# Opening loads put in order of need, the chain ahead of step 0 rewritten, and the row chain moved into the same step

## The edit

Loads: Wv, Wo, x of batch 0, the two halves of Wg1, x of batch 1 and Wg2 are on the SP queue in this order; the ACT queue has cols, row and consts. The weights lie in memory as they lie in a partition (one run of 2 KB instead of two of 1 KB). The index and the dimension numbers travel in cols. The permutation is one matrix of 128 columns inside consts instead of four (256 KB of their own); consts grows from 203 to 333 columns.

Ahead of step 0: the small products have 8 moving columns instead of 128, the sum of attn stands before the transposes of x, the copy to `lane_r` moves from POOL to ACT, one of the two evacuations of batch 0 moves from ACT to DVE, and the split of Wg1 (`wg_hi`, `wg_lo`) stands before the rows' split. Step 0: one product makes `all_rows`, and POOL makes the four `ln_rhs` from it by four masks; before, four products and two copies on DVE made them.

Row chain: the variance of batch `s - 1` stands at the head of step `s` on DVE, ACT does the last squares before its first tile, and the rows of batch `s - 1` are transposed and copied at the end of step `s` rather than in step `s + 1`, whose brackets come right after its first gate.

```diff
-            sp.dma_start(wv_sb[:], wvT.rearrange("(k p) e -> p k e", p=P)).then_inc(s_wv, 16)
-            sp.dma_start(consts_sb[:], consts).then_inc(s_consts, 16)
-            sp.dma_start(wo_sb[:], woT.rearrange("(k p) e -> p k e", p=P)).then_inc(s_wo, 16)
+            sp.dma_start(wv_sb[:].rearrange("p k e -> p (k e)"), wv).then_inc(s_wv, 16)
+            sp.dma_start(wo_sb[:].rearrange("p k e -> p (k e)"), wo).then_inc(s_wo, 16)
             sp.dma_start(x_sb[:, 0], x_v[0]).then_inc(x_loaded[0], 16)
-            sp.dma_start(wg_x[:, :, 0:D], wg1T[0:D].rearrange("(k p) e -> p k e", p=P)).then_inc(s_wgx, 16)
+            sp.dma_start(wg_a[:].rearrange("p k e -> p (k e)"), wga).then_inc(s_wga, 16)
+            sp.dma_start(wg_x[:, :, 0:D], wgx.rearrange("p (k e) -> p k e", k=KB)).then_inc(s_wgx, 16)
             sp.dma_start(x_sb[:, 1], x_v[1]).then_inc(x_loaded[1], 16)
+            sp.dma_start(wg2_sb[:], wg2.to_broadcast([P, D])).then_inc(s_wg2, 16)
...
-            pool.wait_ge(s_consts, 16)
-            pool.tensor_copy(lane_r[:], consts_sb[:, K_LANE:K_LANE + BATCH].unsqueeze(2).to_broadcast([P, BATCH, P])).then_inc(lane_ready, 1)
-            pool.wait_ge(lane_ready, 1)
...
                 if has(s, -1):
-                    if s < SLOTS:
-                        pool.wait_ge(xg_gain_ready, BATCH // 2 if s else 1)
+                    pool.wait_ge(xg_gain_ready, (s + 1) // 2 + 1)
                     scaled_x(s + 1, o, ((s + 1) // SLOTS + 1) * 16)
+                if s == 0:
+                    pool.wait_ge(s_consts, 16)
+                    pool.wait_ge(all_rows_ready, 1)
+                    for i in range(TILES):
+                        pool.tensor_scalar(ln_rhs[:, i], all_rows[:], consts_sb[:, K_TILE + i:K_TILE + i + 1], None, ALU.mult).then_inc(ln_rhs_ready, 1)
...
             act.dma_start(cols_sb[:], cols).then_inc(s_cols, 16)
-            act.dma_start(index_sb[:], index).then_inc(s_index, 16)
             act.dma_start(row_sb[:], row).then_inc(s_row, 16)
-            act.dma_start(wg_a[:], wg1T[D:2 * D].rearrange("(k p) e -> p k e", p=P)).then_inc(s_wga, 16)
-            act.dma_start(wg2_sb[:], wg2.to_broadcast([P, D])).then_inc(s_wg2, 16)
-            act.dma_start(perm_sb[:], perm.rearrange("p (i n) -> p i n", i=TILES)).then_inc(s_perm, 16)
+            act.dma_start(consts_sb[:], consts).then_inc(s_consts, 16)
...
+            act.wait_ge(s_consts, 16)
+            nc.scalar.activation(lane_r[:], consts_sb[:, K_LANE:K_LANE + BATCH].unsqueeze(2).to_broadcast([P, BATCH, P]), ACT.Copy).then_inc(lane_ready, 1)
+            nc.scalar.activation(perm_r[:], consts_sb[:, K_PERM:K_TILE], ACT.Copy).then_inc(perm_ready, 1)
             act.wait_ge(gain_ready, 1)
-            for k in range(KB):
-                evacuate(0, k, xT[:, 0, k])
+            evacuate(0, 0, xT[:, 0, 0])
             act.wait_ge(half_ready, 1)
-            act.wait_ge(s_perm, 16)
-            nc.scalar.activation(perm_r[:], perm_sb[:], ACT.Copy).then_inc(perm_ready, 1)
+            act.wait_ge(first_k1_ready, 1)
+            act.wait_ge(s_wgx, 16)
+            act.wait_ge(cov_ready, 1)
+            nc.scalar.activation(wg_hi[:], wg_x[:, 0], ACT.Copy).then_inc(wg_hi_ready, 1)
...
-                behind, done = has(s, 1), has(s, 2)
+                behind = has(s, 1)
                 first = s == 0
                 o = (u + 1) % SLOTS
+                if s <= LAST:
+                    if behind:
+                        square(2, s - 1, o)
+                        tanh()
+                        square(3, s - 1, o)
+                    tile(0)
                 if s < LAST:
-                    tile(0)
+                    evacuate(s + 1, 0, xT[:, o, 0])
+                    act.wait_ge(xT_ready, (s + 1) * KB)
+                    nc.scalar.activation(xT_hi[:, o], xT[:, o, 0], ACT.Copy).then_inc(xT_hi_ready, 1)
+                    tile(1)
+                    evacuate(s + 1, 1, xT[:, o, 1])
+                    tile(2)
                     if first:
-
-                        act.wait_ge(s_wgx, 16)
-                        act.wait_ge(cov_ready, 1)
-                        nc.scalar.activation(wg_hi[:], wg_x[:, 0], ACT.Copy).then_inc(wg_hi_ready, 1)
-                    if done:
-                        rows_high()
+                        act.wait_ge(all_rows_psum, 1)
+                        nc.scalar.activation(all_rows[:], e_bank[1][:, 0:D], ACT.Copy).then_inc(all_rows_ready, 1)
+                    tile(3)
                     if behind:
-                        tanh()
-                        square(2, s - 1, o)
-                        square(3, s - 1, o)
-                    tile(1)
-                    evacuate(s + 1, 0, xT[:, o, 0])
-                    act.wait_ge(xT_ready, (s + 1) * KB + 1)
-                    nc.scalar.activation(xT_hi[:, o], xT[:, o, 0], ACT.Copy).then_inc(xT_hi_ready, 1)
-                    tile(2)
-                    evacuate(s + 1, 1, xT[:, o, 1])
-                    tile(3)
+                        rows_high(s - 1)
                     square(0, s, u)
                     square(1, s, u)
                 elif s == LAST:
-                    tanh()
-                    square(2, s - 1, o)
-                    rows_high()
-                    tile(0)
-                    square(3, s - 1, o)
                     tile(1)
                     tile(2)
                     square(0, s, u)
                     square(1, s, u)
+                    rows_high(s - 1)
                     tile(3)
                 elif s == LAST + 1:
                     square(2, LAST, o)
                     square(3, LAST, o)
                     tanh()
-                    rows_high()
                 else:
                     scaled_last(PAIR)
-                    rows_high()
+                    rows_high(LAST)
...
+            dve.wait_ge(xT_psum, KB)
+            nc.vector.tensor_scalar(xT[:, 0, 1], turn[1][:], gain[:, 1, 0:1], None, ALU.mult).then_inc(first_k1_ready, 1)
...
+            dve.wait_ge(wg_hi_ready, 1)
+            nc.vector.tensor_tensor(wg_lo[:], wg_x[:, 0], wg_hi[:].bitcast(f32), ALU.subtract).then_inc(wg_lo_ready, 1)
...
+                def variance():
+
                     var_terms()
                     var_square()
                     var_sum()
                     var_scale()
                     var_done()
-                    rows_split()
+
+                behind, done = has(s, 1), has(s, 2)
+                first = s == 0
+
+                if s <= LAST:
+                    if behind:
+                        logit(3, s - 1, o)
+                    if done:
+                        rows_split(s - 2)
+                    if first:
+                        dve.wait_ge(s_wg2, 16)
+                    if behind:
+                        variance()
+                    logit(0)
+                    if first:
+                        x_gains(0)
+                    if s == 1:
+                        x_gains(2)
+                    if done:
+                        combine(0)
+                        combine(1)
+                    logit(1)
+                    if done:
+                        combine(2)
+                        combine(3)
+                    if s < LAST:
+                        low_part()
+                    if first:
+                        x_gains(1)
+                    if s == 1:
+                        x_gains(3)
+                    logit(2)
+                    if s == LAST:
+                        rows_split(s - 1)
+                elif s == LAST + 1:
+                    logit(3, LAST, o)
                     combine(0)
                     combine(1)
+                    variance()
                     combine(2)
+                    combine(3)
                 else:
-                    combine(3, s - 3, o)
-                    rows_split()
+                    rows_split(LAST)
...
-                    last = mm(e_bank[1][:, e * P:(e + 1) * P], wv_sb[:, k, e * P:(e + 1) * P], cond_wide[:, k],
+                    last = mm(e_bank[1][:, e * BATCH:(e + 1) * BATCH], wv_sb[:, k, e * P:(e + 1) * P], cond[:, k],
...
+            pe.wait_ge(s_row, 16)
+            mm(h_bank[1][:, 0:D], lane_ones, bg1_row, start=True, stop=False)
...
+            pe.wait_ge(a_lanes_ready, 1)
+            pe.wait_ge(cleared, 2)
+            for k in range(KB):
+                last = mm(e_bank[1][:, 0:BATCH], ones[:], a_lanes[:, k, 0:BATCH], start=(k == 0), stop=(k == KB - 1))
+            last.then_inc(a_sum_ready, 1)
+
+            pe.wait_ge(s_consts, 16)
...
+                pe.wait_ge(perm_ready, 1)
+                pe.wait_ge(ss_a_ready, 1)
+                mm(e_bank[1][:, 0:D], perm_r[:], row_parts[:], start=True, stop=True).then_inc(all_rows_psum, 1)
+
+            def x_gains(n):
+
                 pe.wait_ge(row_parts_ready, 1)
-                pe.wait_ge(perm_ready, 1)
-                pe.wait_ge(xg_gain_ready, 1)
-                for i in range(TILES):
```

(160 more changed lines are left out.)

40 lines of the change are left out of this document (12 added, 28 removed).

## The computation

```python
mask = (noise < 0.8)                      # noise is cond_1024, (8, 256)
# a row of the mask that is all zero gets a one at fallback_idx
x = x + mask[:, None, :] * x              # x is (8, 512, 256)
# second layer, on the new x
v = memory @ Wv.T + bv                    # memory is cond_1024
attn = v @ Wo.T + bo
attn_b = broadcast attn over the tokens
h1 = gelu(concat([x, attn_b], -1) @ Wg1.T + bg1)
g = sigmoid(h1 @ Wg2.T + bg2)
fused = g * attn_b + (1.0 - g) * x
x = x + (fused - mean(fused)) * rsqrt(var(fused) + 1e-5) * gamma + beta
```

## Where the time went without the edit

| | before |
|---|---|
| median of three runs | 77.8 us |
| the profiled execution's own time | 78.88 us |
| its span in the profile | 77.0 us |
| busy: PE / DVE / ACT / POOL | 65.5 / 51.3 / 49.6 / 39.5 us |
| moved by DMA | 10.04 MB |
| loads of 256 KB, issue to landing: Wv, Wo, Wg1 (attn half), Wg1 (x half), perm | 3.1, 5.5, 5.8, 8.5, 8.5 us |

### One profiled run, no edit

How to read it: one execution, slowest core, us unless ns; L and a number is a source line. 1 busy time by engine, 2 the same in 40 slices (tenths; PEclk the granted TensorE clock), 3 DMA queues, 4 the chain that set the end, 5 groups by cost and what they waited for, 6 DMA issues and landing times.

```text
span 77.0 us, 1550 instructions
## 1 busy us (share of the span) xinstructions
PE 65.5 (85%) x469; PEld 58.5 (76%) x469; DVE 51.3 (67%) x205; ACT 49.6 (64%) x174; POOL 39.5 (51%) x79
## 2 busy tenths in 40 slices
PE   4992499995999569999999999999999999947820
PEld 4982388883899369998998999899899899747610
DVE  0184015699989992797499199479749959956630
ACT  0070063448459928998799699699879994951430
POOL 7250000059902969839919946973990922728000
PEclk9999999999999999999999999999999999999998
DMA  0989894000044034005901930960520240060535
GB/s 4 240 248 317 272 363 187 0 0 9 0 111 166 0 104 168 4 0 202 334 17 70 339 136 0 294 251 0 209 77 0 83 194 4 0 273 0 207 128 211
DMA packets 4410, 10.04 MB, mean 131 GB/s; under 512 B 689, under 2 KB 1970, under 8 KB 4402
## 3 DMA queue, kind: packets, MB, share of 16 engines
q1 hardware_dynamic: 3408, 9.02, 33.2%
q10 hardware_dynamic: 994, 0.94, 3.9%
HBM read 5.76 MB, written 4.19 MB: 129 GB/s over the span
## 4 chain that ended last, share of the span: by engine, by line
DVE 34%; PE 32%; ACT 13%; DMA 9%; issue 5%; SPq 2%; ACTq 0%
PE bank L808 15%; DVE xg L572 11%; DMA x_sb<-in_x 9%; DVE junk_v L549 7%; ACT junk_a L389 6%; DVE xT_lo L556 4%; DVE gsa L594 3%; DVE wg_lo L629 3%; PE bank L855 3%; PE bank L832 2%; ACT lhs_hi L401 2%; PE bank L815 2%; PE bank L726 2%; PE bank L696 1%; ACT stat L382 1%
## 5 line engine op out<-in xcount | busy, mean ns | idle before, releaser
L296 POOL TENSOR_TENSOR xg<-x_sb,xg_gain 128x1024 f32<-128x1024 f32 x8 | 19.1, 2395 | 14.5 <-DVE xg_gain L562 14.5
L808 PE MATMUL bank<-wg_x,xT 128*128 128x266 f32 x72 | 22.2, 399 | 2.8 <-DVE z L549 2.5
L808 PEld LDWEIGHTS bank<-wg_x,xT 128*128 128x128 f32 x72 | 11.3, 190 | 4.9 <-DVE z L549 4.5
L389 ACT ACTIVATE junk_a<-bank,stat 128x256 f32<-128x256 f32 x32 | 14.9, 472 | 0.0
L309 POOL TENSOR_TENSOR rs<-ve,minus_half 128x4 f32<-128x4 f32 x8 | 8.3, 1038 | 12.2 <-DVE ve L610 12.2
L367 ACT ACTIVATE xT<-bank,gain 128x512 f32<-128x512 f32 x16 | 10.9, 686 | 5.1 <-PE bank L726 5.1
L572 DVE SCALAR_TENSOR_TENSOR xg<-xg,pt,bank 128x256 f32<-128x256 f32 x30 | 13.3, 476 | 1.2 <-PE bank L855 1.2
L549 DVE CUSTOM_DVE_ANT_0 junk_v<-bank,wg_sb 128x256 f32<-128x256 f32 x32 | 13.0, 418 | 0.7 <-ACT bank L383 0.7
L808 PE MATMUL bank<-wg_hi,xT_hi 128*128 128x266 f32 x28 | 13.5, 482 | 0.0
L382 ACT ACTIVATE stat<-bank 128x9 f32<-128x9 f32 x32 | 5.8, 180 | 11.1 <-PE bank L815 11.0
L383 ACT ACTIVATE bank<-bank 128x256 f32<-128x256 f32 x32 | 12.4, 386 | 0.0
(11 more groups left out here) (99 smaller groups left out, 112.2 us busy)
## 6 DMA issues: line engine op xcount, KB each, us to landing
x_sb<-in_x SPq DMA_DIRECT2D x8, 512.0 KB, 3.9
out<-xg SPq DMA_DIRECT2D x6, 512.0 KB, 2.9
out<-xg SPq DMA_DIRECT2D x3, 256.0 KB, 2.0
wv_sb<-in_wvT SPq DMA_DIRECT2D x1, 256.0 KB, 3.1
wo_sb<-in_woT SPq DMA_DIRECT2D x1, 256.0 KB, 5.5
wg_a<-in_wg1T ACTq DMA_DIRECT2D x1, 256.0 KB, 5.8
wg_x<-in_wg1T SPq DMA_DIRECT2D x1, 256.0 KB, 8.5
perm_sb<-in_perm ACTq DMA_DIRECT2D x1, 256.0 KB, 8.5
```

Of the source, the lines that this page charges most:

```text
L296: pool.tensor_tensor(xg[:, b], x_sb[:, x_slot(b, u)], xg_gain[:, b:b + 1].to_broadcast([P, TILES, D]), ALU.mult).then_inc(xg_ready, 1)
L389: nc.scalar.activation(junk_a[:, u, i], e_pair(b, u, i // 2)[:, (i % 2) * D:(i % 2 + 1) * D], ACT.Square, bias=stat[:, u, i, BATCH:BATCH + ...
L808: mm(h_bank[i % 2][:, 0:GATE_COLS], x1, w, start=(n == 0), stop=False)
```

## Expected

It took the end to hang on x of batch 0, then DVE in steps 0 and 1, then PE; gains of 2.4, 1.1, 0.5 and 0.6 us, 4.6 less 0.4 for new waits, gave 73.6 us, range 72.2 to 75.6.

## Measured

Change in run time: +5.1%.

The changed kernel takes 82.63 us, the median of four runs, against 78.03 us for the kernel before: it is slower, by a ratio of 1.051 with an interval of 1.040 to 1.061. The forecast was 73.6 us.

A forecast was written before the change was run, and what follows sets the result against it.

The forecast's parts named there:

- the opening, up to the first gate: Up to the first gate, bound by x of batch 0 landing: the first gate comes 2.4 us earlier.
- steps 0 and 1: Bound by DVE waiting beside POOL passes: up to 2 us less wait, part given back by POOL's new work, 1.1 us gain.
- steps 2 to 6: Middle steps, bound by PE with the same work: no more than 0.1 us gain each, 0.5 us in five.
- step 7 and the drain: At the end, batch 6's bracket no longer stands between the variance and the warm-up products: 0.6 us gain.
- the danger: In step 1, POOL makes ln_rhs and must finish batch 0's rows before the step can end, giving part back; no separate size.
- The 1.6 us: Opening: some 0.4 MB of loads no longer compete ahead of x, at about 250 GB/s, worth 1.6 us.
- The 0.8 us: Opening: shorter PE queue behind x (sum and bias row moved ahead) and the split evacuation give about 0.8 us.
- The waits in steps 0 and 1: On DVE: wg_lo moves ahead of POOL's passes and two copies leave DVE, removing up to 2 us of wait.
- the 5 us expected of it: Follow-up forecast for ln_rhs on ACT: PE idles under 1 us in step 1, 5 us less, about 77 us.
- The way to the other side: PE stands at the rows' transpose every step, 0.8 us in each of seven, 79 us; slower by over 1%: chance 0.03.

The follow-up runs named there:

- both edits: Changed kernel with ln_rhs on ACT instead of POOL and 128 columns in the small products: two fastest 76.95 and 76.73 us, ratio 0.989 to the kernel before.

## Afterwards

### Why the prediction was wrong

The prediction said 73.6 us; the kernel takes 82.6 us, 5.1% more than before. Two causes make the loss. The larger is work that the change gave to POOL in step 1: with it moved to ACT, the changed kernel took 78.84 us instead of 80.95. The other is the narrowing of the small products from 128 columns to 8, which by itself made the kernel before 4.7% slower. With both taken out, the changed kernel took 76.84 us on the chip where it had taken 80.95, 1.1% under the kernel before.

By stretches of the two profiles (77.0 and 81.3 us): the opening, up to the first gate, lost 1.15 us where the prediction counted a gain of 2.4; steps 0 and 1 lost 2.4 us where it counted a gain of 1.1; steps 2 to 6 lost 0.1 us where it counted a gain of 0.5; step 7 and the drain lost 0.6 us where it counted a gain of 0.6. In a second profile of the changed kernel the opening was 0.3 us shorter than before the change, and steps 0 and 1 lost 2.8 us.

**POOL in step 1.** This is the larger part in the changed kernel: with the four `ln_rhs` products (one table of rows times four masks) moved from POOL to ACT it took 2.1 us less, and 3.5 us less when the small products had their 128 columns as well. The prediction named the danger, that POOL "must finish the rows of batch 0 before step 1 can end", and said that this "gives part back" of the 2 us that it hoped to gain in steps 0 and 1. It counted 1.1 us of gain there, so it allowed 0.9 us for all of it, without pricing the products. On POOL each takes 0.9 us, 3.62 us for the four, in the profile after the change; they stand between two passes over x of 2.35 us, ahead of the rows of batch 0, and the same change moved the transpose of those rows from step 2 into step 1, in front of everything else that PE has to do. PE stood 4.1 us there, and then ran at a granted clock of 0.50 for about 3 us more. This is the failed step: the term for steps 0 and 1 gave 0.9 us to the work that POOL took over and to its deadline, and the runs showed 3.6 us of work and a stall of 4.1 us. POOL's busy share (39.5 us of 77 before the change) did not show this, as the added work lay on the one stretch in which it has a deadline.

**The small products.** This is the second failed step: the products with Wv, Wo and of the sum ahead of step 0 have no term in the prediction, which is a cost of nothing. Narrowing their moving side from 128 columns to 8 is less work, and looks harmless. In the kernel before, this edit by itself cost 3.7 us (a ratio of 1.047; 82.03 us against 78.16 us): the transposes of x took 1.97 us instead of 1.09 us, and PE was well under its full rate until about 18 us. In the changed kernel, whose first gate came at 13.75 us in spite of x landing 3.2 us earlier (12.28 us in a second profile, 11.17 us with the columns put back), putting the 128 columns back was worth 0.6 us with the masks on POOL and 2.0 us with the masks on ACT; the first rests on one execution of the changed kernel, the second on one of the kernel with the masks on ACT. Why they are less than 3.7 us stays open: both profiles of the changed kernel are of executions of 83 to 84 us, and none shows the opening of one of 81 us.

**The loads.** It said that the first gate would come 2.4 us earlier, 1.6 us of it from an earlier landing of x and 0.8 us from a shorter queue of PE behind x and the split evacuation. The 1.6 us were nearly right: with the loads alone in the kernel before, the first gate came 1.3 us earlier and the kernel took 1.1 us less. The 0.8 us did not come: with loads, order and 128 columns together, in a profile with the transposes of x at their short length (1.04 us), the first gate came at 11.17 us, 1.4 us earlier than before the change. In the changed kernel x landed at 6.26 us, 3.2 us earlier and more than was hoped for, but the transposes of x stand in PE's queue behind the chain Wv, Wo, sum, and they began at 10.51 us.

**The waits in steps 0 and 1.** It counted up to 2 us from `wg_lo` (the low part of Wg1) being moved ahead of POOL's passes over x, and from two copies that leave DVE. `wg_lo` fell from 2.43 to 0.44 us, and step 0 from 9.0 to 7.1 us: right. The block itself was not removed, however. Before the change a product of 128x4 of the variance (`gsa`) took 2.28 us behind such a pass. With the four products moved to ACT, the block met the variance again, which now stands ahead of the first logit of step 1: a copy of 128x4 took 2.33 us instead of 0.16, and PE waited 2.3 us for the logit. This wait is 1.7 us longer than the one at that place in the changed kernel (0.6 us), which is most of why that move gave back 2.1 us and not the 5 us expected of it. The Trainium skill, "SBUF — State Buffer", section "Who interferes with whom", says that VectorE and GpSimd share one pair of ports as an exclusive lock, so that a copy in a mode that takes the pair, or an instruction with two inputs in SBUF, waits until a GpSimd instruction that reads SBUF and came first has ended. The trace agrees: the copy ended as POOL's pass ended, at 26.2 us.

**Middle steps and drain.** It gave the middle steps no more than 0.1 us each, and from gate to gate they went from 6.41 to 6.37 us; the stretch of steps 2 to 6 was 0.1 us longer all the same, as step 2 began at the lower clock. It gave the drain 0.6 us. From the start of step 7 to the end the kernel before took 15.6 us, the changed one 16.2 us: PE's fourth gate of step 7 began 4.9 us after its first instead of 4.0 us, as ACT does two squares and the tanh, and DVE the variance, ahead of the first logit. What the earlier bracket saved behind it was less than that.

**The way to the other side** was put at 79 us, with PE standing at the rows' transpose in all seven steps. The place was right and the extent wrong: it stands there once, in step 1, for 4.1 us, while in the middle steps POOL's rows are ready in time (in step 6 at 63.42 us for a transpose at 64.12 us).

### What to carry to other kernels

Before work goes to a lightly loaded engine, lay out that engine's queue for the step that receives it and ask which result behind it has a reader that cannot wait; busy share says nothing about that. Price the move from a row of that engine, here 0.9 us for 256 columns on POOL. When small products are narrowed in an opening, right behind the warm-up products, compare the length of the unchanged products behind them: if the transposes double, the saved columns were not a saving. A change made of several parts that each shift an order needs a run of each part alone: here the loads gave 1.1 us, which the rest hid.

### What the runs showed of the hardware

- Eight columns instead of 128 in the small products ahead of step 0 made the kernel 3.7 us slower (ratio 1.047). Eight transposes of x behind them took 1.95 to 1.97 us in all four profiles of kernels with 8 columns, and 1.04 to 1.09 us in three of four with 128. In one profile of the changed kernel the eight-column products with Wv and Wo ran at full rate (1.01 and 1.06 us for eight); the record has the granted clock falling within 7.0 to 8.5 us, in which PE was busy 1.02 us with the four of the sum, and at 0.50 up to 14 us.
- The record of the clock does not fit the products at the start of a program: in the changed kernel's first profile it says 1.00 over 0 to 13.75 us, while eight transposes span 1.95 us, as eight do at a recorded 0.50 (1.91 us) and not as at 1.00 (1.04 us). The Trainium skill, "TensorE: Matmul & The Clock Gate", section "Seeing it yourself", warns that the clock events of a trace have been seen to be unreliable; by this trace that holds, and the length of a known product is the better witness.
- 128 columns are no guarantee. In one execution of the changed kernel with both edits PE was at the low rate up to 14 us all the same, and it took 81.78 us, where two others took 76.7 to 77.0 us.
- After the wait of 4.1 us PE came back at a granted clock of 0.50, and stayed there for 3 us in one run and for over 5 us in another, with PE busy all the time. In a third the record still has 1.00 when PE comes back at 30.53 us, and 0.50 from 31.3 to 34.3 us. After a wait of 2.3 us it kept 1.00 in one run and fell to 0.50 in another.
- A copy of 128x4 on DVE took 2.33 us beside a pass of POOL over 128x1024, and 0.15 to 0.23 us in every other step.
